# A graph-attention kernel: plain matmul accumulation in place of a seven-product scheme

**Profile.** One profiled execution on the slowest core, in us unless ns is written; L12 is line 12 of the kernel. 1 busy time (PEld: TensorE's weight loads), 2 busy tenths in 40 slices (PEclk: granted clock), 3 DMA queues, 4 the chain that ended last, 5 costly groups with the idle time before them and its releaser, 6 DMA issues.

```text
span 167.6 us, 2172 instructions; the slowest of 8 cores (164.5 to 167.6 us)
## 1 busy us (share of the span) xinstructions
PE 146.9 (88%) x620; PEld 117.7 (70%) x620; DVE 111.9 (67%) x155; ACT 63.3 (38%) x103; POOL 50.9 (30%) x60
## 2 busy tenths in 40 slices
PE   6699889449549999789999999999999999999950
PEld 6588558236337888468888888888888888888830
DVE  0454699999994569968778796898624653366332
ACT  0472696727611543710524316468321022202000
POOL 1000049975930890730301103000003224422621
PEclk9999999956965999999999999999999999999995
DMA  4899830000033000000613334090000323241111
GB/s 140 163 300 250 292 110 0 4 0 0 0 107 144 0 2 4 0 0 0 199 55 127 125 105 146 0 232 24 0 0 0 102 86 116 78 121 67 63 63 63
DMA packets 6443, 13.77 MB, mean 82 GB/s; under 512 B 672, under 2 KB 928, under 8 KB 6432
## 3 DMA queue, kind: packets, MB, share of 16 engines
q1 hardware_dynamic: 6288, 13.50, 26.3%
q10 hardware_dynamic: 144, 0.13, 0.3%
HBM read 11.53 MB, written 2.10 MB: 81 GB/s over the span
## 4 chain that ended last, share of the span: by engine, by line
PE 58%; DVE 9%; issue 9%; DMA 8%; SPq 5%; POOL 4%; ACT 3%; POOLq 0%; DVEq 0%; ACTq 0%
PE ps L310 20%; PE ps L312 19%; PE ps L311 19%; DMA xt_raw<-x_t 8%; POOL probs L962 3%; SPq L276 3%; DVE s_lo L690 3%; DVE b_lo L711 1%; POOL probs L907 1%; DVE a_lo L683 1%; SPq L267 1%; SPq L271 1%; DVE probs L703 1%; DVE probs L740 1%; ACT s_hi L491 1%
## 5 line engine op out<-in xcount | busy, mean ns | idle before, releaser
L310 PE MATMUL ps<-b_hi 128*128 128x512 f32 x64 | 24.9, 389 | 0.0
L311 PE MATMUL ps<-b_lo,b_hi 128*128 128x512 f32 x64 | 24.9, 389 | 0.0
L312 PE MATMUL ps<-b_hi,b_lo 128*128 128x512 f32 x64 | 24.9, 389 | 0.0
L753 DVE TENSOR_TENSOR b_lo<-probs,b_hi 128x1024 fp32r<-128x1024 f32 x8 | 9.8, 1226 | 16.9 <-ACT b_hi L569 16.9
L569 ACT CAST b_hi<-probs 128x1024 fp32r<-128x1024 f32 x8 | 8.4, 1050 | 25.8 <-PE ps L312 25.8
L310 PE MATMUL ps<-b_hi,s_hi 128*128 128x512 f32 x32 | 12.7, 395 | 1.8 <-DVE b_lo L711 1.8
L980 POOL TENSOR_TENSOR var_eps<-moments,eps 128x1 f32<-128x1 f32 x7 | 1.3, 192 | 42.1 <-DVE moments L786 42.1
L310 PE MATMUL ps<-w_hi,xt_hi 128*128 128x512 f32 x32 | 12.8, 399 | 1.3 <-DVE xt_lo L657 1.3
L310 PEld LDWEIGHTS ps<-b_hi 128*128 128x128 f32 x64 | 12.0, 188 | 2.5
L312 PEld LDWEIGHTS ps<-b_hi,b_lo 128*128 128x128 f32 x64 | 12.0, 188 | 2.5
L311 PEld LDWEIGHTS ps<-b_lo,b_hi 128*128 128x128 f32 x64 | 12.0, 188 | 2.4
(11 more groups left out here) (102 smaller groups left out, 330.3 us busy)
## 6 DMA issues: line engine op xcount, KB each, us to landing
xt_raw<-adj_t SPq DMA_DIRECT2D x8, 512.0 KB, 3.5
xt_raw<-x_t SPq DMA_DIRECT2D x8, 256.0 KB, 13.0
xt_raw<-x SPq DMA_DIRECT2D x8, 256.0 KB, 3.6
out<-xt_raw SPq DMA_DIRECT2D x8, 256.0 KB, 2.0
probs<-wk_t SPq DMA_DIRECT2D x4, 256.0 KB, 6.7
probs<-w SPq DMA_DIRECT2D x1, 1024.0 KB, 11.3
probs<-wq_t SPq DMA_DIRECT2D x3, 256.0 KB, 7.5
probs<-wq_t ACTq DMA_DIRECT2D x1, 128.0 KB, 3.2
```

The source lines that it names most:

```text
L310: pe.matmul(dst, left[0], right[0], start=first, stop=False, skip_group_check=onto)
L311: pe.matmul(dst, left[0], right[1], start=False, stop=False, skip_group_check=onto)
L312: return pe.matmul(dst, left[1], right[0], start=False, stop=last, skip_group_check=onto)
L753: nc.vector.tensor_tensor(p_lo[:, n % 2, :, :], probs[:, :, tile(n)], p_hi[:, n % 2, :, :].bitcast(F32), ALU.subtract).then_inc(p_split, 1)
```

**Timings so far.**

| | us |
|---|---|
| measured, median of 3 | 168.48 |
| profiled execution: span of the slowest core | 167.6 |
| TensorE matmuls busy (620 instructions, 32 of them warm-up) | 146.9 |
| VectorE busy (155 instructions) | 111.9 |
| ScalarE busy (103 instructions) | 63.3 |
| GpSimd busy (60 instructions) | 50.9 |

**Task.**

```python
# x: (8, 1024, 512) f32; adj: (8, 1024, 1024) int32; w, wq, wk: (512, 512) f32
output = einsum('bni,io->bno', x, w)
q, k   = einsum('bni,io->bno', x, wq), einsum('bni,io->bno', x, wk)
alpha  = einsum('bno,bmo->bnm', q, k)
alpha  = maximum(alpha, 0) * (adj != 0)
alpha  = softmax(alpha, axis=1)
y      = x + einsum('bnm,bmo->bno', alpha, output)
return (y - mean(y)) / sqrt(var(y) + 1e-5)          # over the last axis
```

**Change tried.** The seven-product scheme goes, with all its sums, differences and stores. The parts of A are made from PSUM directly; the projection takes 96 matmuls (84 before), the scores 192 (168 before), and every mask takes its scores from a PSUM bank, one row tile (two banks) after the other. V takes four tiles between projection and scores and four after the scores. The x^T loads go ahead of w, the graph has two buffers used by turns, and four row tiles of x are loaded as soon as x^T is split. The warm-up has 64 matmuls for 32, and ScalarE runs one small Exp at the start. The last quarter of A waits for all its parts first.

```diff
-    WARM = 32
+    WARM = 64
...
+        s_ps = [[ps[:, (2 * m + h) % 4, :] for h in range(NH)] for m in range(MT)]
...
+            for h in range(NH):
+                for k in range(KT):
+                    sp.dma_start(xt_raw[:, k, half(h)], x_t[tile(k), half(h)]).then_inc(xt_loaded[h * KT + k], DMA)
             sp.dma_start(w_raw, w.rearrange("(k p) e -> p k e", p=P)).then_inc(w_loaded, DMA)
...
+            sp.wait_ge(xt_split, KT * NH)
+            for m in range(2):
+                sp.dma_start(graph[:, m, :], adj_t[tile(m), :]).then_inc(graph_loaded[m], DMA)
             for n in range(XS):
+                sp.dma_start(rows[:, n, :], x[tile(n), :]).then_inc(rows_loaded[n], DMA)
+            for m in range(2, MT):
+                sp.wait_ge(masked, NH * (m - 1))
+                sp.dma_start(graph[:, m % 2, :], adj_t[tile(m), :]).then_inc(graph_loaded[m % 2], DMA)
...
+            pe.wait_ge(wqk_split, 2 * KT)
+            q_w, k_w = 2 * KT - 2, 2 * KT - 1
+            for t in range(KT):
+                passes(a_ps[t], (wqk_hi[:, q_w, tile(t)], wqk_lo[:, q_w, tile(t)]),
+                       (wqk_hi[:, k_w, :], wqk_lo[:, k_w, :]), False, True).then_inc(a_done, 1)
...
+            for t in range(KT):
+                pe.wait_ge(a_split, t + 1)
+                pe.wait_ge(xt_split, t + 1)
+                for e in range(KT):
+                    mm = passes(q_ps[0][e], (a_hi[:, t, tile(e)], a_lo[:, t, tile(e)]),
+                                (xt_hi[:, t, half(0)], xt_lo[:, t, half(0)]), t == 0, t == KT - 1)
+                    if t == KT - 1:
+                        mm.then_inc(q_done, 1)
+            for e in range(KT):
+                for t in range(KT):
+                    if e == 0:
+                        pe.wait_ge(xt_split, KT + t + 1)
+                    mm = passes(q_ps[1][e], (a_hi[:, t, tile(e)], a_lo[:, t, tile(e)]),
+                                (xt_hi[:, t, half(1)], xt_lo[:, t, half(1)]), t == 0, t == KT - 1)
+                mm.then_inc(q_done, 1)
+            pe.wait_ge(q_split, KT)
+            for m in range(EARLY):
                 make_v(m)
-            def group(g, operands, ready):
...
+            for m in range(MT):
+                for h in range(NH):
+                    i = NH * m + h
+                    if i < 4:
+                        pe.wait_ge(q_split, KT + i + 1 if h == 0 else 2 * KT)
+                    else:
+                        pe.wait_ge(masked, i - 3)
+                    for e in range(KT):
+                        mm = passes(s_ps[m][h], (xt_hi[:, e, tile(m)], xt_lo[:, e, tile(m)]),
+                                    (q_hi[:, h * KT + e, :], q_lo[:, h * KT + e, :]), e == 0, e == KT - 1)
+                    mm.then_inc(scored, 1)
...
+            def split_a(t):
+                act.wait_ge(a_done, t + 1)
+                nc.scalar.activation(a_hi[:, t, :], a_ps[t], ACT.Copy, scale=-1.0).then_inc(a_hi_done, 1)
+            def split_q(h, e):
+                act.wait_ge(q_done, h * KT + e + 1)
+                nc.scalar.copy(q_hi[:, h * KT + e, :], q_ps[h][e]).then_inc(q_hi_done, 1)
...
+            nc.scalar.activation(primer[:, :], eps[:, :], ACT.Exp)
...
+            def split_q(h, e):
+                dve.wait_ge(q_hi_done, h * KT + e + 1)
+                nc.vector.tensor_tensor(q_lo[:, h * KT + e, :], q_ps[h][e], q_hi[:, h * KT + e, :].bitcast(F32),
+                                        ALU.subtract).then_inc(q_split, 1)
+            def mask(m, h):
+                dve.wait_ge(scored, NH * m + h + 1)
+                if h == 0:
+                    dve.wait_ge(graph_loaded[m % 2], DMA * (m // 2 + 1))
+                nc.vector.scalar_tensor_tensor(out=probs[:, m, half(h)], in0=graph[:, m % 2, half(h)], scalar=0.0,
+                                               in1=s_ps[m][h], op0=ALU.not_equal, op1=ALU.mult).then_inc(masked, 1)
...
+            for m in range(MT):
+                mask(m, 0)
+                mask(m, 1)
+                clip(m)
+                if m >= 1:
+                    invert(m - 1)
+                if 2 <= m < 2 + EARLY:
+                    split_v(m - 2)
```

More of the change, by code:

```diff
@@ L74, in graph_attention_layernorm @@
         xt_lo = sb("xt_lo", [P, KT, N], F32R)
-        s_hi = sb("s_hi", [P, 4 * KH, BANK], F32R)
-        s_lo = sb("s_lo", [P, 4 * KH, BANK], F32R)
         w_hi = sb("w_hi", [P, KT, D], F32R)
         w_lo = sb("w_lo", [P, KT, D], F32R)
[L81 to L96, removed]
+        a_hi = sb("a_hi", [P, KT, D], F32R)
+        a_lo = sb("a_lo", [P, KT, D], F32R)
+        b_hi = sb("b_hi", [P, 2 * KT, BANK], F32R)
+        b_lo = sb("b_lo", [P, 2 * KT, BANK], F32R)
+        wqk_hi, wqk_lo = b_hi, b_lo
+        q_hi, q_lo = b_hi, b_lo
+        v_hi = sb("v_hi", [P, MT, D], F32R)
+        v_lo = sb("v_lo", [P, MT, D], F32R)
+        p_hi = sb("p_hi", [P, 2, MT, P], F32R)
+        p_lo = sb("p_lo", [P, 2, MT, P], F32R)
         probs = sb("probs", [P, MT, N], F32)
@@ L103, in graph_attention_layernorm @@
         w_raw = probs[:, KT:KT + 2, :].rearrange("p a (k e) -> p (a k) e", e=D)
[L104 to L107, removed]
         xt_raw = sb("xt_raw", [P, KT, N], F32)
@@ L113, in graph_attention_layernorm @@
         v_raw = sb("v_raw", [P, EARLY, D], F32)
-        p1 = [v_raw[:, EARLY - 1, :]] * KH + [rows[:, i % 2, :] for i in range(PAIRS)]
         least = sb("least", [P, MT], F32)
@@ L124, in graph_attention_layernorm @@
         minus_half = sb("minus_half", [P, 1], F32)
+        primer = sb("primer", [P, 1], F32)
         ps = ctx.enter_context(nc.psum_tensor("ps", [P, 8, BANK], F32))
         a_ps = [ps[:, t, :] for t in range(KT)]
-        v_ps = [ps[:, bank, :] for bank in (4, 5, 3, 4, 5, 4, 6, 7)]
-        group_ps = [[ps[:, bank, :] for bank in ((6, 7, 0), (1, 2, 3))[g % 2]] for g in range(GROUPS)]
-        mix_ps = [ps[:, 1 + n % MIX, :] for n in range(MT)]
+        q_ps = [[ps[:, 4 + e, :] for e in range(KT)], [ps[:, e, :] for e in range(KT)]]
+        v_ps = [ps[:, 4 + m % 4, :] for m in range(MT)]
+        s_ps = [[ps[:, (2 * m + h) % 4, :] for h in range(NH)] for m in range(MT)]
+        mix_ps = [ps[:, n % MIX, :] for n in range(MT)]
         warm_ready = sem("warm_ready")
@@ L137, in graph_attention_layernorm @@
         w_loaded = sem("w_loaded")
-        xt_loaded = [sem(f"xt_loaded{i}") for i in range(XT)]
+        xt_loaded = [sem(f"xt_loaded{i}") for i in range(KT * NH)]
         graph_loaded = [sem(f"graph_loaded{i}") for i in range(2)]
@@ L148, in graph_attention_layernorm @@
         xt_split = sem("xt_split")
[L149 to L152, removed]
         a_done = sem("a_done")
-        a_stored = sem("a_stored")
-        at_summed = sem("at_summed")
         a_hi_done = sem("a_hi_done")
         a_split = sem("a_split")
+        q_done = sem("q_done")
+        q_hi_done = sem("q_hi_done")
+        q_split = sem("q_split")
         v_done = sem("v_done")
@@ L161, in graph_attention_layernorm @@
         v_split = sem("v_split")
[L162 to L183, removed]
+        scored = sem("scored")
+        masked = sem("masked")
         clipped = sem("clipped")
@@ L205, in tile @@
             return slice(m * P, (m + 1) * P)
[L207 to L259, removed]
         block = ctx.enter_context(nc.Block())
@@ L271, in _ @@
                     sp.dma_start(wqk_raw[:, 2 * k, :], wq_t[tile(k), :]).then_inc(wq_loaded[k], DMA)
+            for h in range(NH):
+                for k in range(KT):
+                    sp.dma_start(xt_raw[:, k, half(h)], x_t[tile(k), half(h)]).then_inc(xt_loaded[h * KT + k], DMA)
             sp.dma_start(w_raw, w.rearrange("(k p) e -> p k e", p=P)).then_inc(w_loaded, DMA)
[L274 to L288, removed]
+            sp.wait_ge(xt_split, KT * NH)
+            for m in range(2):
+                sp.dma_start(graph[:, m, :], adj_t[tile(m), :]).then_inc(graph_loaded[m], DMA)
             for n in range(XS):
-                sp.dma_start(rows[:, n % XS, :], x[tile(n), :]).then_inc(rows_loaded[n % XS], DMA)
+                sp.dma_start(rows[:, n, :], x[tile(n), :]).then_inc(rows_loaded[n], DMA)
+            for m in range(2, MT):
+                sp.wait_ge(masked, NH * (m - 1))
+                sp.dma_start(graph[:, m % 2, :], adj_t[tile(m), :]).then_inc(graph_loaded[m % 2], DMA)
             for n in range(MT):
@@ L307, in _, with passes @@
         def _(pe):
[L308 to L312, removed]
+            def passes(dst, left, right, first, last):
+                pe.matmul(dst, left[0], right[0], start=first, stop=False)
+                pe.matmul(dst, left[0], right[1], start=False, stop=False)
+                return pe.matmul(dst, left[1], right[0], start=False, stop=last)
             def make_v(m):
@@ L328, in _ @@
                 pe.matmul(ps[:, 7, 0:P], zeros[:, :], zeros[:, :], start=True, stop=True)
-            for k in range(KT):
+            for k in range(KT - 1):
                 q_w, k_w = 2 * k, 2 * k + 1
@@ L346, in _ @@
```

(326 more changed lines are left out.)

115 lines of the change are left out of this document (removed).

**Predicted.** TensorE was taken to bound the kernel wherever its operands are ready. A's end at 19.3, 1 for a split, 129.0 for matmuls and 6.0 after make 155.3; 0.9 and 1.3 more give 157.5 us, 8 in 10 between 154.3 and 161.5.

**Effect.** New time over old: 0.9457, so faster.

The kernel after takes 159.19 us (median of 4 runs, 158.96 to 159.54), the kernel before beside it 168.55 us. The ratio is 0.9457 with a 95% interval of 0.9421 to 0.9494: 9.4 us less.

A forecast was written before the change was run, and what follows sets the result against it.

The forecast's parts named there:

- some 16 us: TensorE waiting in the kernel before, mostly from 22.5 to 50 us, plus 2.9 us from 54 to 82 us, all on the path.
- 36 more matmuls: Matmuls the change adds by dropping the seven-product scheme, priced at 8.0 us on TensorE.
- sum over the new order: Stage times of the new kernel added up: 155.3 us, then 0.9 and 1.3 us more, giving 157.5 us.
- 27.39 busy us of 27.5: VectorE from 22.5 to 50 us in the kernel before, said to be busy with differences and splits.
- end of A, start of the projection: A ends at about 19.3 us as before; 1 us allowed for the split of its first tile.
- 576 matmuls: After A: 96 projection, 96 V, 192 scores and 192 mix, at 0.224 us each, 129.0 us.
- after the last matmul: Rest of the kernel behind TensorE's last matmul: about 6.0 us, from 7.1 less 1.09.
- small waits between stages: Allowance of 1.3 us for short waits where one stage follows another.
- from the profiled span to the median: Measured median stood 0.9 us above the profiled span in the kernel before; the same was added to the forecast.
- allowances for waits: The 1 us for the split of A's first tile and the 1.3 us for small waits between stages.
- The strongest way to a slower kernel: Score stage: graph loads taking 13.0 us for 3.5 make tiles 8 us, not 5.4; six add 16 us, about 173 us.

**Why the prediction was right, and where a term was off.**

**The direction and its main cause.** The prediction said that TensorE lost some 16 us where the seven-product scheme formed operands, that these come back, and that 36 more matmuls take 8.0 us of them. That was right. With all operand sums and their splits left out of the kernel before, and its products and fetches kept, it took 152.5 us, 15.8 us less than before's 168.3 us. 36 matmuls at 0.227 us on top make 160.7 us; the plain kernel with the fetch order of before took 160.91 us, and with its own 159.19 us. The main cause of the gain is that TensorE no longer waits for VectorE to form and split operands: 117 matmuls instead of 64 from 22.5 to 50 us, and no wait after the warm-up.

The prediction held two accounts that do not agree: 16 us back less 8.0 us for the matmuls is a gain of 8 us, while its sum over the new order, 157.5 us, is a gain of 11 us. The 16 us left out the half clock behind the waits (from 50 to 54 us 11 matmuls in the kernel before, 19 now, some 1.8 us) and 1.1 us of short waits for the split of x^T ahead of 22.5 us, so the close match of 16 and 15.8 us is partly luck. The measured gain, 9.4 us, lies between the two accounts; the terms of the sum are taken up below.

**What kept VectorE busy.** The prediction put its 27.39 busy us of 27.5 down to the differences and splits, that is, to their amount. It named the right engine and only half of the reason. Next to a working GpSimd most 128x512 subtractions with both inputs in SBUF took 1.6 to 1.8 us, without it 0.68 us. With GpSimd's eight sums left out and as many VectorE instructions as before the kernel took 160.12 us; with the same sums formed but not waited for, 168.46 us. More than half of the 15.8 us thus hung on eight GpSimd instructions that ran beside VectorE. The Trainium skill, page "SBUF — State Buffer", section "SBUF: two separate sides", states that VectorE and GpSimd share a pair of SBUF ports under an exclusive lock, for which a VectorE instruction with two SBUF inputs contends with a GpSimd instruction that reads SBUF. This case agrees: 1.78 us beside GpSimd and 0.68 us without, but 0.68 us beside it with one input in PSUM. The new kernel forms A's low parts from PSUM and leaves GpSimd idle until the layer norm, so it is rid of both the work and the contention.

**The sum.** It was 157.5 us, and 159.19 us was measured, inside the range of 154.3 to 161.5 us. The terms:

| term, us | predicted | measured |
|---|---|---|
| end of A, start of the projection | 19.3 + 1 | 19.05, no gap |
| 576 matmuls | 129.0 | 132.6 (19.05 to 151.67) |
| after the last matmul | 6.0 | 5.9 |
| small waits between stages | 1.3 | none |
| from the profiled span to the median | 0.9 | 1.6 |

The mis-sized step is the 576 matmuls at 0.224 us each, 3.6 us too little. About half is the rate: matmuls in a row at a granted clock of 1.00 stand 0.227 us apart, while the prediction had divided a stretch by all matmuls that touch it, those cut off at its ends too, which made 0.224. The other half is the clock: all cores had 0.81 to 0.83 from 14 to 27.5 us, with TensorE fully busy since 7.4 us. The allowances for waits, 2.3 us, were not needed and hid most of it; that the total came so close is luck to that extent.

**The strongest way to a slower kernel** was graph loads that land as late as those of x^T and pace the score tiles. They took 3.6 us and nothing waited for them, even when the first of them were issued only once the projection was done. Leaving out 36 score matmuls shortened the kernel by 10.3 us (8.2 us of matmuls, the rest a higher clock at the start) without idle time on TensorE, so neither masks nor graph paced the scores.

**The earlier fetches** were not priced in the prediction. With w ahead of x^T again, and graph and rows late, the kernel took 160.91 us: a wait of 1.3 to 3.8 us ahead of the projection, partly given back by a granted clock of 1.00 where the kernel after had 0.81 to 0.83. So the fetch order gave 1.7 of the 9.4 us net; its worth at an equal clock is not shown.

**What to carry to other kernels.**

A scheme that saves matmuls by sums of operands must be charged with the forming and splitting of these sums at the rate that the engines have side by side. Before work is moved to GpSimd to relieve VectorE, compare in the trace the time of one VectorE instruction with and without GpSimd beside it: here the help made most of them two and a half times as long. Where an engine is busy all the time in a stretch, look at the time of one instruction before counting them.

**What the runs showed of the hardware that was not expected.**

TensorE's granted clock stood at 0.81 to 0.83 on all eight cores from 14 to 27.5 us of the new kernel, between its two levels (1.2 and 2.4 GHz are 0.5 and 1.00), with no idle time since the first matmul at 1.41 us. It was 1.00 again on all cores from 39 us, on two of them after a second stretch at 0.82, with no change in TensorE's load. The mean clock of the cores (0.967 to 0.981) is alike in the kernel's four runs. The kernel with 36 matmuls fewer, which does the same in that stretch, had 1.00 there on all eight cores; it is not known whether both ran on the same chip, and what decides the level stays open. The Trainium skill, page "TensorE: Matmul & The Clock Gate", section "Seeing it yourself", describes a third level of 13/16 (0.8125) from a limit on peak current and says that it holds while the load lasts; the level agrees, and here the clock rose again under the same load.

When TensorE had idled 3.76 us ahead of the projection, in the kernel with the late fetches, its matmuls soon stood 0.43 us apart, which is the 1.2 GHz level, for about 3 us.
